# More resident channels in a triangle product: 72 instead of 64, with one SBUF place for two b blocks and five x slots

### What is the reference?

```python
# x: (1, 512, 512, 128) float32, weights 128 x 128
a = x @ Wa + ba
b = x @ Wb + bb
g = sigmoid(x @ Wg + bg)
update = einsum('bjic,bjkc->bikc', a, b)      # for each channel c: a[:, :, c]^T b[:, :, c]
update = (g * update) @ Wo + bo
y = x + update
out = (y - mean(y)) * rsqrt(var(y) + 1e-5) * gamma + beta     # over the 128 channels
```

### What was edited?

72 channels are resident and 56 spilled (7 groups instead of 8, so 28 parts instead of 32). To make room, x has five slots instead of seven, and the resident channels have 11 places instead of 12: the last block of the first half of b and the first of the second half use one place in turn. The order of jobs is new. A piece of x that serves a and b is read by two steps in a row, b then a (the jobs 3 and 4 and the jobs 6 and 7 of each tile go in turns, with both stage buffers). The first halves of the resident products run beside 8 steps instead of 16. The offsets in SBUF, the PSUM banks of the third stage, the order of the output's columns and the places in the program where the first parts and chunks are loaded follow from it.

```diff
-RESIDENT = 64
+RESIDENT = 72
-PLACES = AB_BLOCKS
+PLACES = AB_BLOCKS - 1
-X_SLOTS = 7
+X_SLOTS = 5
-JOBS = [(4, True, 2), (5, True, 3), (0, True, 0), (0, False, 0), (1, True, 1), (1, False, 1), (2, False, 2), (3, False, 3),
-        (6, True, 4), (7, True, 5), (8, True, 6), (9, True, 7)]
-X_ORDER = [4, 5, 0, 1, 2, 3, 6, 7, 8, 9]
+JOBS = [(4, True, 2), (5, True, 3), (6, True, 4), (0, True, 0), (0, False, 0), (2, False, 2), (1, True, 1), (1, False, 1),
+        (3, False, 3), (7, True, 5), (8, True, 6), (9, True, 7)]
+PAIRED = (3, 6)
+X_ORDER = [4, 5, 6, 0, 2, 1, 3, 7, 8, 9]
 SECOND_HALF_STEPS = range(0, 3 * JOB_STEPS)
-FIRST_HALF_STEPS = range(8 * JOB_STEPS, 12 * JOB_STEPS)
-B_PLACES = {2: 0, 3: 1, 0: 2, 1: 3, 4: 4, 5: 5, 6: 6, 7: 7}
+FIRST_HALF_STEPS = range(9 * JOB_STEPS, 11 * JOB_STEPS)
+B_PLACES = {2: 0, 3: 1, 4: 2, 0: 3, 7: 4, 1: 5, 5: 6, 6: 7}
...
+def resident_place(is_b, block):
+    if not is_b:
+        return block
+    place = B_PLACES[block]
+    return A_BLOCKS + place - place // B_HALF
+
+def tile_steps():
+    steps, n = [], 0
+    while n < len(JOBS):
+        together = 2 if n in PAIRED else 1
+        steps += [(n + m, s) for s in range(JOB_STEPS) for m in range(together)]
+        n += together
+    return steps
...
-        b_first = A_BLOCKS + half * B_HALF
+        b_first = A_BLOCKS + half * (B_HALF - 1)
...
+    order = [(tile * len(JOBS) + n, s) for tile in range(ROW_TILES) for n, s in tile_steps()]
...
             def store_block(n):
-                sp.wait_ge(evacuated, (n + 1) * JOB_STEPS)
+                sp.wait_ge(evacuated, last_step[n] + 1)
...
-            sp.wait_ge(projected, PROJECTED - 4)
+            sp.wait_ge(projected, PROJECTED - 2)
             stored_tiles(sp, 1)
             load_part(0)
-            sp.wait_ge(projected, PROJECTED - 1)
-            stored_tiles(sp, 2)
-            load_part(1)
             store_block(len(jobs) - 1)
             sp.wait_ge(projected, PROJECTED)
             sp.wait_ge(stored[0], 16 * (len(jobs) // STAGES))
+            stored_tiles(sp, 2)
+            load_part(1)
+            last = (2 * ROW_TILES - 1) * residents.QUADS
             stored_tiles(sp, 3)
+            sp.wait_ge(residents.products, last + 3)
             load_part(2)
-            sp.wait_ge(residents.products, (2 * ROW_TILES - 1) * residents.QUADS + residents.TAIL)
             stored_tiles(sp, 4)
-            for part in range(3, RING):
-                load_part(part)
+            sp.wait_ge(residents.products, last + 5)
+            load_part(3)
+            sp.wait_ge(residents.products, last + 7)
+            load_part(4)
             for part in range(RING, PARTS):
                 sp.wait_ge(parts_done, part - RING + 1)
                 load_part(part)
                 if part == PARTS - RING:
                     load_x(0)
-                    load_x(1)
-            for chunk in range(2, CHUNK_SLOTS):
-                sp.wait_ge(parts_done, PARTS - RING + chunk - 1)
+            for chunk in range(1, CHUNK_SLOTS):
+                sp.wait_ge(parts_done, PARTS - RING + chunk)
                 load_x(chunk)
...
-            for n, (tile, _, is_b, ab_block) in enumerate(jobs):
-                if n >= STAGES:
+            for step, (n, s) in enumerate(order):
+                if s == 0 and n >= STAGES:
                     dve.wait_ge(stored[n % STAGES], 16 * (n // STAGES))
```

More of the change, by code:

```diff
@@ L37 @@
 PIECES = X_COLS // PIECE
-RESIDENT = 64
+RESIDENT = 72
 SPILLED = P - RESIDENT
-PLACES = AB_BLOCKS
+PLACES = AB_BLOCKS - 1
 GROUP = 8
 GROUPS = SPILLED // GROUP
-EARLY_BANKS_GROUP = 1 if GROUPS % 2 == 0 else 0
+EARLY_BANKS_GROUP = 1
 RUN = GROUP * BLOCK
@@ L73 @@
 U_BYTES = P * B_COLS * 4
-REST_BYTES = 79872
-X_PIECE_AT = 32768
+REST_BYTES = 80896
+X_PIECE_AT = 44032
 STAGE_AT = X_PIECE_AT + X_SLOTS * PIECE * P * 4
[L78 to L84, removed]
-JOBS = [(4, True, 2), (5, True, 3), (0, True, 0), (0, False, 0), (1, True, 1), (1, False, 1), (2, False, 2), (3, False, 3),
-        (6, True, 4), (7, True, 5), (8, True, 6), (9, True, 7)]
-X_ORDER = [4, 5, 0, 1, 2, 3, 6, 7, 8, 9]
+WEIGHTS_AT = 78848
+RING_AT = [44032, 56320, 0, 12288, 24576]
+X_T_AT = [68608, 16384, 24576, 44032]
+O_T_AT = [0, 8192, 52224, 60416]
+GATED_AT = [32768, 34816, 40960]
+STATS_AT = 76800
+GATE_AT = [36864, 38912]
+JOBS = [(4, True, 2), (5, True, 3), (6, True, 4), (0, True, 0), (0, False, 0), (2, False, 2), (1, True, 1), (1, False, 1),
+        (3, False, 3), (7, True, 5), (8, True, 6), (9, True, 7)]
+PAIRED = (3, 6)
+X_ORDER = [4, 5, 6, 0, 2, 1, 3, 7, 8, 9]
 STEP_COLS = 8
@@ L201, in __init__ @@
         self.ps_early = banks[:, 6:8, :].rearrange("p b (n k) -> p b n k", n=4)
[L202 to L206, removed]
+        self.ps_u = [banks[:, first:first + 4, :].rearrange("p b (n k) -> p (b n) k", n=2) for first in (0, 4)]
+        self.small = banks[:, 7, 0:12 * BATCH_TILES].rearrange("p (s n i) -> p s n i", s=2, n=6)
+        self.ps_g = banks[:, 5, :]
+        self.ps_t = banks[:, 6, :]
+        self.ps_o = banks[:, 0:5, :].rearrange("p b (t c) -> p b t c", t=TILES)
 def build(nc, x_cols, x_tokens, Wa, ba, Wb, bb, Wg, bg, Wo, bo, gamma, beta, out):
@@ L214, in build, with piece_of @@
     jobs = [(tile,) + job for tile in range(ROW_TILES) for job in JOBS]
[L216 to L221, removed]
+    order = [(tile * len(JOBS) + n, s) for tile in range(ROW_TILES) for n, s in tile_steps()]
+    final_step, last_step = [None] * (ROW_TILES * PIECES), [None] * len(jobs)
+    def piece_of(n, s):
+        tile, x_block, _, _ = jobs[n]
+        return tile * PIECES + JOB_STEPS * X_ORDER.index(x_block) + s
+    for step, (n, s) in enumerate(order):
+        final_step[piece_of(n, s)] = step
+        last_step[n] = step
     def beside(step):
@@ L305, in load_piece @@
                     sp.wait_ge(projected, final_step[piece - X_SLOTS] + 1)
-                sp.dma_start(c.x_piece[:, (piece + 1) % X_SLOTS].rearrange("p i j -> p (i j)"),
-                             x_cols[piece]).then_inc(piece_in[(piece + 1) % X_SLOTS], 16)
+                sp.dma_start(c.x_piece[:, piece % X_SLOTS].rearrange("p i j -> p (i j)"),
+                             x_cols[piece]).then_inc(piece_in[piece % X_SLOTS], 16)
             def store_block(n):
                 tile, _, is_b, ab_block = jobs[n]
-                sp.wait_ge(evacuated, (n + 1) * JOB_STEPS)
+                sp.wait_ge(evacuated, last_step[n] + 1)
                 sp.dma_start(ab_scratch[:, tile, :, place_of(is_b, ab_block), :].rearrange("g p f -> p g f"),
@@ L328, in _ @@
             for n in range(len(jobs) - 1):
-                while loaded < loads and (loaded < X_SLOTS or final_step[loaded - X_SLOTS] < (n + 1) * JOB_STEPS):
+                while loaded < loads and (loaded < X_SLOTS or final_step[loaded - X_SLOTS] <= last_step[n]):
                     load_piece(loaded)
@@ L393, in _ @@
             pe.wait_ge(weights_in, 32)
[L394 to L412, removed]
+            for step, (n, s) in enumerate(order):
+                is_b = jobs[n][2]
+                piece = piece_of(n, s)
+                pe.wait_ge(piece_in[piece % X_SLOTS], 16 * (piece // X_SLOTS + 1))
+                if step >= PSUM_SLOTS:
+                    pe.wait_ge(evacuated, step - PSUM_SLOTS + 1)
+                for i in range(STEP_COLS):
+                    last = nc.tensor.matmul(c.ps_ab[:, step % PSUM_SLOTS, i, :],
+                                            c.x_piece[:, piece % X_SLOTS, i, :],
+                                            c.w_ab[:, P:2 * P] if is_b else c.w_ab[:, 0:P],
+                                            start=i % (N // P) == 0, stop=True, skip_group_check=True)
+                last.then_inc(projected, 1)
+                if step % TILE_STEPS in (SECOND_HALF_STEPS.start, FIRST_HALF_STEPS.start):
+                    pe.wait_ge(evacuated, step)
+                for unit in beside(step):
+                    residents.multiply(pe, unit)
             pe.wait_ge(evacuated, PROJECTED)
@@ L582, in add_bias_spilled @@
                 return nc.vector.tensor_tensor(out[:, :, columns, :], products_of, bias, ALU.add)
-            for n, (tile, _, is_b, ab_block) in enumerate(jobs):
-                if n >= STAGES:
+            for step, (n, s) in enumerate(order):
+                if s == 0 and n >= STAGES:
                     dve.wait_ge(stored[n % STAGES], 16 * (n // STAGES))
[L588 to L597, removed]
+                _, _, is_b, ab_block = jobs[n]
+                where = resident_place(is_b, ab_block)
+                columns = slice(s * STEP_COLS, (s + 1) * STEP_COLS)
+                dve.wait_ge(projected, step + 1)
+                add_bias(c.resident[:, :, where, columns], step % PSUM_SLOTS, 0, RESIDENT, is_b)
+                add_bias_spilled(c.stage[:, n % STAGES], columns, step % PSUM_SLOTS, is_b).then_inc(evacuated, 1)
+                for unit in beside(step):
+                    if unit % residents.QUAD == residents.QUAD - 1:
```

(5 more changed lines are left out.)

### What did one profiled run look like?

How to read it: one execution, slowest core, us unless ns; L and a number is a source line. 1 busy time by engine, 2 the same in 40 slices (tenths; PEclk the granted TensorE clock), 3 DMA queues, 4 the chain that set the end, 5 groups by cost and what they waited for, 6 DMA issues and landing times.

```text
span 842.0 us, 14288 instructions; the slowest of 8 cores (828.8 to 842.0 us)
## 1 busy us (share of the span) xinstructions
PE 781.2 (93%) x5760; PEld 740.5 (88%) x5760; DVE 483.4 (57%) x1456; ACT 183.5 (22%) x394; POOL 143.6 (17%) x66
## 2 busy tenths in 40 slices
PE   4988999999999989999989999988869999999993
PEld 4888999999999989999989999888768888888882
DVE  2565666766666665677646731010000688888887
ACT  0000000000000000000000001000011599999996
POOL 0000000000000000000000000000000188888885
PEclk9999999999999999999999999999988999999998
DMA  6989999699999799997999999999996144555424
GB/s 201 306 243 287 316 294 330 193 282 307 313 337 282 215 252 299 310 317 241 247 300 314 289 280 336 341 336 340 336 342 238 51 176 184 192 200 195 156 101 151
DMA packets 84114, 219.56 MB, mean 261 GB/s; under 512 B 4816, under 2 KB 54992, under 8 KB 75984
## 3 DMA queue, kind: packets, MB, share of 16 engines
q1 hardware_dynamic: 82896, 218.25, 81.9%
q10 hardware_dynamic: 1152, 0.39, 0.3%
HBM read 151.52 MB, written 67.11 MB: 260 GB/s over the span
## 4 chain that ended last, share of the span: by engine, by line
PE 63%; DMA 30%; DVE 6%; issue 0%; ACT 0%; SPq 0%; DVEq 0%
PE banks L403 26%; DMA ab_scratch<-stage 17%; DMA ring<-ab_scratch 12%; PE banks L144 9%; PE banks L486 7%; PE banks L432 7%; PE banks L446 6%; PE banks L466 4%; PE banks L479 3%; DVE resident L572 2%; DVE stage L572 1%; DMA x_piece<-in_x_cols 1%; DVE u_all L159 1%; DVE o_t L756 0%; DVE stage L582 0%
## 5 line engine op out<-in xcount | busy, mean ns | idle before, releaser
L403 PE MATMUL banks<-w_ab,x_piece 128*128 128x128 f32 x3072 | 368.9, 278 | 25.2 <-DMA x_piece<-in_x_cols 15.1
L403 PEld LDWEIGHTS banks<-w_ab,x_piece 128*128 128x128 f32 x3072 | 358.6, 195 | 27.2 <-issue 15.8
L572 DVE TENSOR_TENSOR resident<-banks,bias_ab 128x512 f32<-128x512 f32 x192 | 132.2, 689 | 174.0 <-DMA ab_scratch<-stage 97.6
L775 POOL TENSOR_TENSOR o_t<-o_t,gamma_b 128x1024 f32<-128x1024 f32 x30 | 71.2, 2375 | 687.5 <-ACT o_t L547 687.5
L446 PE MATMUL banks<-ring 128*128 128x256 f32 x512 | 134.6, 419 | 17.4 <-DMA ring<-ab_scratch 17.3
L446 PEld LDWEIGHTS banks<-ring 128*128 128x128 f32 x512 | 126.2, 335 | 25.8 <-DMA ring<-ab_scratch 23.8
L144 PE MATMUL banks<-resident 128*128 128x128 f32 x1024 | 133.3, 276 | 2.0 <-DVE u_all L157 1.0
L144 PEld LDWEIGHTS banks<-resident 128*128 128x128 f32 x1024 | 123.5, 192 | 3.8 <-DVE u_all L157 1.4
L518 ACT ACT_TABLE_LOAD x1 | 1.3, 1283 | 513.0 <-PE banks L446 513.0
L547 ACT ACTIVATE o_t<-banks,shift,scale 128x128 f32<-128x128 f32 x256 | 95.5, 460 | 1.3 <-DVE shift L697 1.2
L572 DVE TENSOR_TENSOR stage<-banks,bias_ab 128x512 f32<-128x512 f32 x128 | 87.2, 681 | 0.0
(11 more groups left out here) (28 smaller groups left out, 304.4 us busy)
## 6 DMA issues: line engine op xcount, KB each, us to landing
x_piece<-in_x_cols SPq DMA_DIRECT2D x160, 512.0 KB, 11.6
ab_scratch<-stage SPq DMA_DIRECT2D x48, 1024.0 KB, 12.4
ring<-ab_scratch SPq DMA_DIRECT2D x32, 1536.0 KB, 19.1
x_t<-in_x_tokens SPq DMA_DIRECT2D x16, 1024.0 KB, 5.4
out_dram<-o_t SPq DMA_DIRECT2D x15, 1024.0 KB, 3.9
out_dram<-o_t SPq DMA_DIRECT2D x4, 256.0 KB, 3.1
bias_ab<-in_L_conv_ba ACTq DMA_DIRECT2D x1, 64.0 KB, 5.4
w_ab<-in_L_conv_Wa SPq DMA_DIRECT2D x1, 64.0 KB, 3.1
```

Of the source, the lines that this page charges most:

```text
L403: last = nc.tensor.matmul(c.ps_ab[:, step % PSUM_SLOTS, i, :], c.x_piece[:, (piece + 1) % X_SLOTS, i, :], c.w_ab[:, P:2 * P] if is_b else ...
L572: return nc.vector.tensor_tensor(out, products_of, bias, ALU.add)
L775: nc.gpsimd.tensor_tensor(tiles, tiles, by_row(c.gamma_b, rows), ALU.mult).then_inc(scaled, 1)
```

### What were the times without the change?

| | before |
|---|---|
| median of 2 runs | 839.15 us (839.11 to 839.18) |
| profiled execution: its own time / span of its slowest core | 843.88 us / 842.0 us |
| TensorE products, busy | 781.2 us (93%) |
| VectorE / ScalarE / GpSimd busy | 57% / 22% / 17% |
| HBM read / written | 151.52 MB / 67.11 MB |
| idle of VectorE that ended with a landed store of a stage buffer | 97.6 us, 30 times |
| chain that ended last: TensorE / DMA / VectorE | 63% / 30% / 6% |

### Faster or slower?

Run time went up by 9.2%.

| | before | after |
|---|---|---|
| median (range, runs) | 846.78 us (839.11 to 933.53, 10) | 923.52 us (919.05 to 986.19, 11) |
| ratio after / before, 95% interval | | 1.0921 (1.0853 to 1.0990) |
| profiled execution: its own time / span of its slowest core | 843.88 / 842.0 us | 926.9 / 925.1 us |
| TensorE products, busy | 781.2 us (93%) | 806.9 us (87%) |
| HBM read / written | 151.52 / 67.11 MB | 145.23 / 60.82 MB |

The change made the kernel 9% slower. Some executions run in a slower state, with one die at a lower clock, the upper ends of both ranges among them; the ratio leaves them out.

A forecast was written before the change was run, and what follows sets the result against it. The prediction took TensorE and the DMA engines as both nearly full in the first stage, and the DMA engines as full in the second. It summed 839 - 20 + 12.5 + 5 = 836 us, range 820 to 855.

The forecast's parts named there:

- the place: First stage, around the 8 pairs: two stage buffers asked for again one step after their store's issue, 16 times in all.
- 20 us off for four parts fewer on their way back and one load put later: Second stage, DMA engines full: 7.3 MB less at 339 GB/s are 21.7 us on the path, taken as 20.
- the third stage unchanged: Last stage, from about 650 us: not touched by the change.
- The step that failed: First stage, 16 waits for stores: 1 to 2 us each, 16 to 32 us; old stalls mostly go, net 5 us more.
- 12.5 us for more resident channels: First stage, TensorE: seven eighths of 14.3 us for 128 more resident instructions at 0.112 us.
- The landing: First stage stores: landing 6 to 7 us after issue instead of 12.4; three PSUM slots take up about 4.5 to 5.
- What goes: First stage: today's stalls, about 16 us after the start, mostly go, set against 16 to 32 us of new waits.
- The slower outcome that the prediction named: First stage: stores land only after 8 us, 16 turns stall TensorE 3 us or more each, 863 us; slower 0.16.

### Why was the prediction wrong?

**The main cause.** The kernel became 9% slower (1.0921, 1.0853 to 1.0990) chiefly because the b and a products of a block that serves both now go in turns, step by step. The turns need both stage buffers at once, and with two buffers each is asked for again one step after its store was issued, where four steps lay between before. VectorE waits for the store to land, and TensorE stands still behind it: 56.3 us in 16 waits, 3.5 us each, where 10.1 us stood before. With the slower matrix products after the pauses (16.9 us) that is 63 of the 103 us by which the first stage grew. It is shown by two kernels that differ by one stage buffer only: with the job order and the turns of the change at 64 channels and seven x slots the kernel took 924.6 us, and with a third stage buffer 825.7 us, 1.5% less than the kernel before (0.9848, 0.9738 to 0.9958). A third buffer beside 72 channels was not tried. Taking the turns alone out of the changed kernel brought 923.5 us down to 875.4 us. That is still 4% above the kernel before (1.0425, 1.0315 to 1.0535): more waiting for x with five slots, and the split quads below, remain.

**What was right.** The prediction named the place: 16 times in the run a stage buffer is asked for one step after its store was issued, and the three PSUM slots take up only a part of that wait. It took 20 us off for four parts fewer on their way back and one load put later: the second stage went from 168.1 to 147.9 us. It held the third stage unchanged: 192.1 and 192.4 us.

**The step that failed: 1 to 2 us for each of the 16 waits, and 5 us net.** With 12.5 us for more resident channels the first stage was to become 17.5 us longer; it became 103.0 us longer. Three things were wrong in that term.

1. The landing. The prediction took 6 to 7 us from a store's issue to its landing, and had the PSUM slots take up 4.5 to 5 of it. In the tile shown three of the four stores landed after 6.9 to 7.2 us, which left pauses of 1.5 to 2.8 us. But the job between the two pairs issues its store about 11 us behind the two stores of the first pair, with x pieces asked for between, and that one landed after 11.7 us: a pause of 6.6 us. It was alike in two of the other three tiles (11.4 and 11.8 us, pauses of 6.3 and 6.7 us); in the first tile the longest pause, 7.3 us, came behind the store ahead of the first pair, which landed after 12.8 us. The median landing was 9.1 us. All 16 waits were priced with one figure.
2. The clock. In the tile shown TensorE ran at a granted clock of 1.00 in the stretches around and at 0.90 in the one with the four pauses; between the levels of 1.2 and 2.4 GHz that is a fifth of the stretch at the lower one. After pauses of 1.3 and 1.5 us 112 instructions took 12.74 us, after pauses of 2.5 to 7.3 us 14.3 to 15.0 us. Over the run the same 3,072 projection instructions were busy 385.8 us instead of 368.9 us (368.7 us with the turns alone taken out), so the pauses cost another 16.9 us, for which the sum had nothing.
3. What goes. The prediction set the old stalls, about 16 us after the start, against the new ones and had most of them go. They were 10.1 us behind stage writes, 3.6 us for x (15.1 less the 11.5 for the first piece) and 2.0 us before resident products. The first gave way to the new 56.3 us, and the other two did not go but grew, to 4.6 us (15.2 less 10.6) and 18.7 us.

The Trainium skill, Perfetto Trace Analysis, section Optimization Strategy, takes the same gap repeating on an engine that should be full as a sign that there may be too few buffers for the next tile. The trace agrees, four pauses in each tile behind one wait, and so does the run with one buffer more. The Trainium skill, TensorE: Matmul & The Clock Gate, section HAM oscillation, tells of a kernel that waits for DMA in every tile and restarts on the lower clock each time. The trace agrees in part: the 16.9 us are of that kind, but after the pauses of 1.3 and 1.5 us the instructions ran as fast as without a pause.

**A second term was mis-sized: 12.5 us in the first stage for eight more resident channels.** 72 channels beside eight steps are nine a step, a step then ends inside a quad of four channels (the quads use two PSUM banks in turn), and TensorE waited there for VectorE's sum: 18.7 us of idle time where 2.0 us stood. With whole quads in the changed kernel that wait fell to 2.9 us, the stretch was 5.5 us shorter in each tile (35.0 to 29.5 us), 22 us in four, and the time was 891.6 us. With the turns at 64 channels, eight a step, TensorE idled 1.4 us there. The prediction priced the instructions and did not lay them against the order in which VectorE serves the two banks. That the products were busy 16.6 us longer (133.3 to 149.9 us), near the 14.3 us counted for the run, is partly luck: with whole quads they were busy 143.5 us, 10.2 us longer.

**The slower outcome that the prediction named**, stores that land only after 8 us and stall TensorE for 3 us at each of the 16 waits, had the right mechanism and too low a price: 863 us. With 3.5 us of pause, the clock and the split quads it was 923.5 us.

**The sum as measured**, from the profiled executions: first stage +103.0 us, second -20.2, third +0.3, together +83.1 us (842.0 to 925.1). Of the 103.0, 46.2 us are idle time behind stage writes (56.3 less 10.1), 15.9 us idle time before resident products in that stage (17.4 less 1.5), 16.9 us the projection's longer busy time and 14.6 us that of the resident products in that stage (132.1 less 117.5). The remaining 9.4 us match a smaller overlap of these two groups: the sum of their busy times exceeds TensorE's by 31.8 us before and by 22.2 us after, as products of both kinds alternate beside 68 steps of the run and no longer beside 100.

**What the five x slots did.** Alone, in the kernel before, they cost 1.5% (849.7 us, 1.0072 to 1.0231). The turns do what they are made for: with them TensorE waited 15.2 us for x, and 32.8 us with five slots and without turns. They saved less than the stores took.

### What carries over to other kernels?

When the order of work changes, write down for every buffer how many steps lie between the issue of its store and its next use, and hold that time, plus what PSUM slots can take up, against the landing time that this particular store will see: behind two other stores and queued loads it was 11.7 us where 7 us stood otherwise. Two interleaved jobs want one stage buffer more than two jobs in a row: 8 KB of each partition for a third buffer were worth 99 us at 64 channels and seven slots, and they came from the very place that the change gave to more resident channels. A pause on TensorE is to be priced with the slower restart that can follow it, and products dealt out beside steps should end on whole groups of the banks they share.

### What did the runs show of the hardware?

The landing time of the same store, 896 KB from a stage buffer, ran from 4.1 to 14.5 us in the changed kernel, with a median of 9.1 us. The shortest was issued at 575.85 us, when the last x piece had been asked for 6 us before; in the 38 us around it the DMA share was 0.59. In the stretch with the four pauses, at a share of 0.81, the shortest took 6.9 us. This points to what else the DMA engines carry at the time; no run varied that alone, so it is not shown. The output stores of the third stage, where the share was 0.41, land as fast as the fastest stage store:

```profile
out_dram<-o_t SPq DMA_DIRECT2D x15, 1024.0 KB, 3.9
out_dram<-o_t SPq DMA_DIRECT2D x4, 256.0 KB, 3.3
```

Four times the bytes took 0.6 us more, so most of a small store's time is not its size. DMA: Bandwidth & Descriptors of the Trainium skill, section Anatomy of one DMA, describes for another way of issue a fixed cost of about 2.0 us, most of it the write's receipt; the rows bear out that there is a fixed part and do not tell what it is made of.
